# Start of an attention kernel reordered: own V tiles first, row means through DRAM, x in column halves on two DMA queues

## The chip, the cores and the metric

The kernel runs on all eight cores of one Trainium2 chip. Every core runs the same program on its own 1024 rows of the sequence, and no data goes between cores. The metric is the device time of the slowest core in microseconds (us), lower is better.

## What is computed

x is 8192 rows of 2048 columns, float32. The reference, cut:

```python
xn = _layernorm(x, axis=-1)
q, k, v = (proj(Wq), proj(Wk), proj(Wv))            # of xn: 16 heads of 128
scores = SOFTCAP * jnp.tanh(einsum('bhsd,bhtd->bhst', q, k) * SCALE / SOFTCAP)
allowed = (j <= i) & (i - j < 1024)
p = softmax(where(allowed, scores, min))
s = einsum('bsh,oh->bso', p @ v, Wo)
alpha = mean(abs(weight), axis=1)                    # one value per output column
bw = where(weight >= 0, 1.0, -1.0) * alpha
g = silu(einsum('bsi,oi->bso', xn, bw) + bias)
x = x + s * g
```

## The kernel before, in words

A core loads 2048 rows of x, its own 1024 and the 1024 ahead of them, in 16 tiles of 128 rows, the own rows first (`x_row`). Everything after that uses xn transposed, in `xn_fm`.

**The start (group 0).** For every x tile t: SyncE loads 1 MB into one of six buffers `xbuf`; VectorE takes statistics (L549 to L554, semaphore `x_mv`); GpSimd makes the reciprocal deviation and the shift and writes the normalised tile (L230, L232, L237, `xn_done`); TensorE transposes it in 16 pieces (`x_transpose`, L327, `xtr_mm` after each eight); ScalarE copies the two halves to `xn_fm` (`x_evict`, L483, `xev`). Between these transpositions TensorE computes the 20 projection tiles T0 to T19 of the first two heads, each worth 16 matmuls of 512 columns or 32 of 256: V tiles (`v_tile`, L345), K tiles (`k_tile`, L335), Q tiles (`q_tile`, L354). `block0` says which tile T is, `follow0` which transpositions follow it. A V tile reads two x tiles, a K tile four of one half, a Q tile four of the own rows; the V tiles wait for the copies of their own x tiles with `xev`. ScalarE evicts each projection tile (L511, L515, L508) in program order with the copies. `idle_run(n)` is n matmuls on zeros. The weights of V, K and Q come by GpSimd's DMA queue, converted to bf16 on the way; GpSimd issues them at fixed places among its normalisations.

**Groups 1 to 7.** TensorE computes the next two heads' 20 projection tiles, with one slot of attention of the previous group after each. VectorE also sums the absolute values of the gate weight (`nat`, one half of 128 rows at a time) into `asum`.

**Gate stage.** For each of four column blocks `ob`: the row sums have to reach all partitions as a 128x512 tile of means. VectorE writes four diagonal tiles (`diagonals`), TensorE multiplies them with a constant matrix (L449), and VectorE copies the result to `alpha_b` (L657). Then come eight gate tiles (L457), each scaled by `alpha_b` at its eviction (L671), with the bias added by GpSimd (L278), the tanh by ScalarE (L531). The attention of group 7 runs in the same slots, 9 a block.

**Output stage.** 32 tiles of the last projection (L470).

Of the kernel before, what the change touches and what calls it, by code (L numbers as in the profile page):

```python
# [14 lines left out]
D = 2048  # L15
# [15 lines left out]
    "ident_ld", "const_ld", "half_set", "idle_set", "act_set", "x_st", "x_mv", "x_rstd", "x_nmr", "xn_done", "xtr_mm", "xev",  # L31
    "ones_set", "proj_mm", "ev_act", "ev_dve", "s_mm", "tanh_done", "exp_done", "mask_done",
    "pv_mm", "rc_done", "norm_done", "o_tr", "abs_row", "abs_sum", "diag_set", "sgn_done", "bias_half", "u_done",
    "th_done", "z_done", "out_done", 
)
SEM_RINGS = {"x_ld": NXB, "w_ld": NW, "bias_ld": 4, "nat_ld": 1, "xr_ld": NXR, "y_st": NY}


def build_nc():
# [8 lines left out]
    wfr = nc.dram_tensor("wfr", [D, D], F32, kind="ExternalInput").ap()  # L48
    biasb = nc.dram_tensor("biasb", [128, D], F32, kind="ExternalInput").ap()
# [3 lines left out]
    meanh = nc.dram_tensor("meanh", [128, 128], F32, kind="ExternalInput").ap()  # L53
# [13 lines left out]
    meanm = nc.alloc_sbuf_tensor("meanm", [128, 128], F32)  # L67
# [19 lines left out]
    diag = nc.alloc_sbuf_tensor_at("diag", [128, 4, 128], F32, offset=at(k_fm[0]) + 6144)  # L87
# [36 lines left out]

    def follow0(T):
        if T == 0:
            return (2, 3)
        return (T + 3,) if T <= 12 else ()
# [40 lines left out]
    def prog_sync(e):  # L169
        for t in range(16):  # L170
            if t >= NXB:
                e.wait_ge(S["xn_done"], t - NXB + 1)
            e.dma_start(out=xbuf[t % NXB][:], in_=xs[x_row(t):x_row(t) + 128, :]).then_inc(R["x_ld"][t % NXB], 16)
        e.dma_start(out=bias0[:], in_=biasb[:, 0:512]).then_inc(R["bias_ld"][0], 16)
        def nat_load(k):

            if k >= 1:
                e.wait_ge(S["abs_row"], k)
            e.dma_start(out=nat[:], in_=wfr[(k // 2) * 128:(k // 2) * 128 + 128,
                                           (k % 2) * 1024:(k % 2) * 1024 + 1024]).then_inc(R["nat_ld"][0], 16)  # L180

        for U in range(32):
# [8 lines left out]
            if U >= 1:  # L191
# [27 lines left out]
    def prog_gpsimd(e):  # L219
# [5 lines left out]
        e.wait_ge(R["x_ld"][0], 16)  # L225
        load(w_v(0), wv[0])
        e.wait_ge(S["half_set"], 1)
        for t in range(16):
# [8 lines left out]
            e.tensor_scalar(xn_tm[:, t % NXT], xbuf[t % NXB][:], mv[:, t, 3:4], mv[:, t, 4:5],  # L237
                            ALU.mult, ALU.add).then_inc(S["xn_done"], 1)
# [34 lines left out]
        for ob in range(4):  # L273
            e.wait_ge(S["bias_half"], ob + 1)
            for tc in range(8):
                n = 8 * ob + tc
                e.wait_ge(S["ev_dve"], T_ffn(ob, 1 + tc) - 19)
# [6 lines left out]
            e.wait_ge(S["proj_mm"], T_ffn(ob, 8) + 1)  # L284
# [18 lines left out]
    def prog_tensor(e):  # L303
# [17 lines left out]
        def x_transpose(t):  # L321
            e.wait_ge(S["xn_done"], t + 1)
            if t >= 2:
                e.wait_ge(S["xev"], 2 * (t - 1))
            for half in range(2):
                for dk in range(8 * half, 8 * half + 8):
# [79 lines left out]
        idle_run(16)  # L406
        x_transpose(1)
        idle_run(4)
        for T in range(20):
            if T == 0:  # L410
                e.wait_ge(R["w_ld"][w_v(0) % NW], w_val(w_v(0)))
            if T == 2:
# [3 lines left out]
            a, i = block0(T)  # L416
            if a is None:
                q_tile(0, T, i % 2, i // 2)
            elif i < 2:
# [23 lines left out]
        e.wait_ge(S["const_ld"], 16 * 3)  # L443
        for ob in range(4):
            T = T_ffn(ob, 0)
            bank_free(T)
            e.wait_ge(S["diag_set"], ob + 1)
            for j in range(4):
                m = e.matmul(pr_ps[:, T % 2, j * 128:j * 128 + 128], meanm[:], diag[:, j], start=True, stop=True)  # L449
            m.then_inc(S["proj_mm"], 1)  # L450
            attention(7, 9 * ob)
            e.wait_ge(S["sgn_done"], 2 * (ob + 1))
            for tc in range(8):
                T = T_ffn(ob, 1 + tc)
# [5 lines left out]
                attention(7, 9 * ob + 1 + tc)  # L460
# [13 lines left out]
    def prog_scalar(e):  # L474
        e.dma_start(out=ident[:], in_=identh).then_inc(S["ident_ld"], 16)

# [3 lines left out]
        def x_evict(t):  # L480
            for half in range(2):
# [21 lines left out]
        for T in range(20):  # L503
            e.wait_ge(S["proj_mm"], T + 1)
            a, i = block0(T)
            if a is None:
                oc, qb = i % 2, i // 2
                e.copy(q_fm[0][:, oc, qb * 512:qb * 512 + 512], pr_ps[:, T % 2]).then_inc(S["ev_act"], 1)  # L508
            elif i < 2:
                j = 2 * ((a + 2) % 4) + i  # L510
                e.copy(v_aug[0][:, 2 * j:2 * j + 2, :, 0:128],  # L511
                       pr_ps[:, T % 2].rearrange("p (c h d) -> p c h d", c=2, h=2)).then_inc(S["ev_act"], 1)
            else:
                nb = (a + 2) % 4
                e.copy(k_fm[0][:, i - 2, nb * 512:nb * 512 + 512], pr_ps[:, T % 2]).then_inc(S["ev_act"], 1)  # L515
            for t in follow0(T):
                x_evict(t)
                if t == 8:

                    e.dma_start(out=tri[:], in_=trih).then_inc(S["const_ld"], 16)  # L520
                    e.dma_start(out=meanm[:], in_=meanh).then_inc(S["const_ld"], 16)
# [11 lines left out]
        for ob in range(4):  # L533
            for i in range(9):

                if i >= 2:
                    gate(8 * ob + i - 2)
                elif i == 0 and ob >= 1:
                    gate(8 * ob - 1)
                if 9 * ob + i < 18:  # L540
                    group(7, 9 * ob + i)
        gate(31)

    def prog_vector(e):
        e.memset(q_fm[0][:, 0, 0:512], 0.0).then_inc(S["idle_set"], 1)
        for t in range(16):
            e.wait_ge(R["x_ld"][t % NXB], 16 * (t // NXB + 1))
            for c in range(4):
                m = e.bn_stats(stats[:, t % 2, 6 * c:6 * c + 6], xbuf[t % NXB][:, 512 * c:512 * c + 512])  # L549
# [9 lines left out]
        e.wait_ge(S["xn_done"], 16)  # L559
# [9 lines left out]

        def diagonals(ob):  # L570
            for j in range(4):
                m = e.tensor_scalar(diag[:, j], ident[:], asum[:, 0, 4 * ob + j:4 * ob + j + 1], None, ALU.mult)
            m.then_inc(S["diag_set"], 1)
# [176 lines left out]
```

## Time and profile before

| | |
|---|---|
| Median of 3 runs | 964.73 us (963.43 to 965.52) |
| The profiled execution's own time | 963.08 us |
| Its span on the slowest core (core 6) | 961.5 us |
| Spans of the other seven cores | 959.3 to 961.0 us |
| TensorE busy | 937.8 us, 98% |
| ScalarE, VectorE, GpSimd busy | 37%, 37%, 12% |

The span runs from the first to the last instruction of a core; 1.6 us of the execution's time lie around it. Times in rows are from the start of the span. Busy time of TensorE is modelled from the matmuls' starts, so a busy share of 98% says that it hardly waits, not that it is at its peak.

### The profile page before, as it was taken

The page shows a single profiled execution, that of the slowest core. Times are in us where ns is not written, and L with a number is a line of the kernel's source. Part 1 is how long each engine was busy: PE and PEld are TensorE (multiplying, and loading weights), DVE is VectorE, ACT ScalarE, POOL GpSimd, SP SyncE. Part 2 cuts the span into 40 slices and gives each one's busy share as a digit, 9 for nine tenths or more (in the row PEclk, how much of TensorE's full clock was granted, in tenths as well). Part 3 has the DMA queues.
Part 4 walks back from the last instruction along what each step waited for, and adds up shares of the span by engine and source line. Part 5 has one row for each costly group of instructions (what it writes and reads, how often), then busy time and mean ns, then how long its engine had stood idle before and what let it go on. Part 6 is the DMA issues. An engine that isn't in the chain of part 4 may idle for free.

```text
span 961.5 us, 16307 instructions; the slowest of 8 cores (959.3 to 961.5 us)
## 1 busy us (share of the span) xinstructions
PE 937.8 (98%) x6384; PEld 577.9 (60%) x6492; DVE 352.6 (37%) x750; ACT 355.0 (37%) x374; POOL 117.7 (12%) x129
## 2 busy tenths in 40 slices
PE   7899999999999999999999999999999999999998
PEld 3566548755864785586578558656855554444443
DVE  3662023233332322333233333333335575443333
ACT  2355154534434443444444244435436651100000
POOL 4473000000000000000000000000003344420000
PEclk9799999999999999999999999999999999999999
DMA  9996084352334325143441615333042517559972
GB/s 236 301 292 131 1 153 78 59 107 50 73 72 94 73 51 121 49 73 72 94 72 34 118 49 93 72 77 68 6 83 56 94 24 163 88 96 225 226 210 77
DMA packets 40523, 98.75 MB, mean 103 GB/s; under 512 B 20224, under 2 KB 20480, under 8 KB 33280
## 3 DMA queue, kind: packets, MB, share of 16 engines
q0 software_dynamic: 5760, 41.95, 27.0%
q1 hardware_dynamic: 34112, 55.59, 21.0%
q8 instruction: 53, 0.87, 0.4%
q10 hardware_dynamic: 576, 0.17, 0.1%
q14 instruction: 22, 0.18, 0.1%
HBM read 127.05 MB, written 8.39 MB: 141 GB/s over the span
## 4 chain that ended last, share of the span: by engine, by line
PE 94%; DMA 2%; issue 1%; DVE 1%; ACT 1%; POOL 0%; SPq 0%; DVEq 0%; ACTq 0%; POOLq 0%
PE pr_ps L345 23%; PE pr_ps L335 23%; PE pr_ps L354 11%; PE pr_ps L470 11%; PE pr_ps L457 11%; PE o_ps L389 7%; PE s_ps L374 5%; DMA xbuf<-xs 2%; PE s_ps L377 1%; PE s_ps L327 1%; ACT xn_fm L483 0%; PE pr_ps L449 0%; DVE stats L549 0%; POOL xn_tm L237 0%; DVE om L685 0%
## 5 line engine op out<-in xcount | busy, mean ns | idle before, releaser
L492 ACT ACTIVATE s_ps<-s_ps 128x1024 f32<-128x1024 f32 x144 | 145.2, 1008 | 346.6 <-PE s_ps L374 193.9
L345 PE MATMUL pr_ps<-wring,xn_fm 128*128 128x256 bf16 x2048 | 238.4, 276 | 6.8 <-ACT xn_fm L483 3.6
L335 PE MATMUL pr_ps<-xn_fm,wring 128*128 128x512 bf16 x992 | 227.5, 379 | 1.7
L345 PEld LDWEIGHTS pr_ps<-wring,xn_fm 128*128 128x128 bf16 x2048 | 201.8, 99 | 39.4 <-issue 7.5
L335 PEld LDWEIGHTS pr_ps<-xn_fm,wring 128*128 128x128 bf16 x1024 | 99.2, 98 | 111.6
L498 ACT ACTIVATE ebuf<-s_ps 128x1024 bf16<-128x1024 f32 x144 | 147.5, 1025 | 21.2 <-ACT s_ps L492 0.8
L354 PE MATMUL pr_ps<-xn_fm,wring 128*128 128x512 bf16 x496 | 113.4, 379 | 0.8
L457 PE MATMUL pr_ps<-wring,xn_fm 128*128 128x512 bf16 x498 | 112.4, 379 | 0.9
L470 PE MATMUL pr_ps<-wring,o_fm 128*128 128x512 bf16 x501 | 110.1, 379 | 0.6
L621 DVE CAST k_fm<-pr_ps 128x512 bf16<-128x512 f32 x56 | 38.7, 692 | 181.3 <-PE pr_ps L335 181.3
L624 DVE CAST v_aug<-pr_ps 128x512 bf16<-128x512 f32 x56 | 38.7, 692 | 144.9 <-PE pr_ps L345 144.9
L470 PEld LDWEIGHTS pr_ps<-wring,o_fm 128*128 128x128 bf16 x512 | 50.1, 98 | 60.4
L457 PEld LDWEIGHTS pr_ps<-wring,xn_fm 128*128 128x128 bf16 x512 | 49.7, 98 | 58.1 <-issue 0.3
L354 PEld LDWEIGHTS pr_ps<-xn_fm,wring 128*128 128x128 bf16 x512 | 49.6, 98 | 57.8
L374 PE MATMUL s_ps<-q_fm,k_fm 128*128 128x512 bf16 (+3 forms) x254 | 72.9, 339 | 1.4
L389 PEld LDWEIGHTS o_ps<-v_aug,ebuf 128*128 128x128 bf16 x1152 | 67.9, 97 | 7.6 <-issue 1.4
L389 PE MATMUL o_ps<-v_aug,ebuf 128*128 128x129 bf16 x1152 | 70.6, 219 | 1.1 <-DVE ebuf L594 0.7
L549 DVE BATCH_NORM_STATS2 stats<-xbuf 128x6 f32<-128x512 f32 x64 | 39.6, 681 | 26.9 <-DMA xbuf<-xs 26.8
L685 DVE TENSOR_TENSOR om<-pr_ps,xn_fm 128x512 f32<-128x512 f32 x32 | 22.1, 692 | 60.5 <-PE pr_ps L470 60.5
L628 DVE CAST q_fm<-pr_ps 128x512 bf16<-128x512 f32 x28 | 19.4, 692 | 66.2 <-PE pr_ps L354 66.2
L278 POOL TENSOR_TENSOR ubuf<-ubuf,bias_sb 128x512 f32<-128x512 f32 x24 | 36.3, 1512 | 56.5 <-DVE ubuf L671 54.6
L671 DVE TENSOR_TENSOR ubuf<-pr_ps,alpha_b 128x512 f32<-128x512 f32 x32 | 22.1, 691 | 51.9 <-PE pr_ps L457 51.6
(48 smaller groups left out, 457.1 us busy)
## 6 DMA issues: line engine op xcount, KB each, us to landing
xbuf<-xs SPq DMA_DIRECT2D x16, 1024.0 KB, 17.2
nat<-wfr SPq DMA_DIRECT2D x32, 512.0 KB, 6.8
wring<-wv POOLq DMA_DIRECT2D x8, 1024.0 KB, 10.7
wring<-wk POOLq DMA_DIRECT2D x8, 1024.0 KB, 11.0
wring<-wq POOLq DMA_DIRECT2D x8, 1024.0 KB, 11.7
wring<-wf POOLq DMA_DIRECT2D x8, 1024.0 KB, 10.4
wring<-wo POOLq DMA_DIRECT2D x8, 1024.0 KB, 14.5
xr<-xs SPq DMA_DIRECT2D x32, 256.0 KB, 11.6
```

Of the source, the lines that this page charges most:

```text
L335: m = e.matmul(pr_ps[:, T % 2], w[:, dk, oc * 128:oc * 128 + 128], xn_fm[:, dk, nb * 512:nb * 512 + 512], start=(dk == 0), stop=(dk == 15))
L345: m = e.matmul(pr_ps[:, T % 2, c * 256:c * 256 + 256], xn_fm[:, dk, rows:rows + 128], w[:, dk], start=(dk == 0), stop=(dk == 15))
L354: m = e.matmul(pr_ps[:, T % 2], w[:, dk, oc * 128:oc * 128 + 128], xn_fm[:, dk, 1024 + nb * 512:1024 + nb * 512 + 512], start=(dk == 0), s ...
L374: m = e.matmul(bank[:, 0:cut], k_fm[p][:, h, (kc + s) * 128:(kc + s + 1) * 128], q_fm[p][:, h, q0:q0 + cut], start=True, stop=True)
L389: m = e.matmul(o_ps[:, j, 0:129], ebuf[:, 9 * qB + slot_of(c), j * 128:j * 128 + 128], v_aug[p][:, 4 * qB + c, h, 0:129], start=(c == j), ...
L457: m = e.matmul(pr_ps[:, T % 2], xn_fm[:, dk, 1024 + tc * 128:1024 + tc * 128 + 128], w_half(w_f(ob, dk // 8))[:, dk % 8], start=(dk == 0), ...
L470: m = e.matmul(pr_ps[:, T % 2], o_fm[:, dk, tc * 128:tc * 128 + 128], w_half(w_o(ob, dk // 8))[:, dk % 8], start=(dk == 0), stop=(dk == 15))
L492: e.activation(s_ps[:, b:b + 2], s_ps[:, b:b + 2], AF.Tanh, scale=float(SCALE / CAP)).then_inc(S["tanh_done"], 1)
L498: e.activation(ebuf[:, 2 * k:2 * k + 2], s_ps[:, b:b + 2], AF.Exp, scale=float(CAP)).then_inc(S["exp_done"], 1)
L549: m = e.bn_stats(stats[:, t % 2, 6 * c:6 * c + 6], xbuf[t % NXB][:, 512 * c:512 * c + 512])
L621: m = e.tensor_copy(k_fm[p][:, oc, nb * 512:nb * 512 + 512], pr_ps[:, T % 2])
L624: m = e.tensor_copy(v_aug[p][:, 2 * j:2 * j + 2, :, 0:128], pr_ps[:, T % 2].rearrange("p (c h d) -> p c h d", c=2, h=2))
```

## The change

It has three parts.

1. In the start, the tiles' order is V of the own rows (T0 to T3), K of the own rows (T4 to T7), Q (T8 to T11), then V and K of the other rows. Each of T0, T1 and T2 is followed by two transpositions, with three idle matmuls ahead of each; T3 to T10 by one each. The weights of K are issued after x tile 5 instead of 1, those of Q after 8 instead of 7.
2. x tiles are loaded as two halves of 1024 columns, the first from SyncE's queue and the second from ScalarE's (`x_load2`, inside `x_evict`). The normalisation is done by halves too, with the negated mean made by VectorE, so that GpSimd's shift (L232) is gone; TensorE waits for each half by itself.
3. The means: VectorE scales `asum`, SyncE stores it to a DRAM tensor `means` and loads it back four times, spread over all partitions, as `alpha[0..3]`. The diagonals, the matmuls on them and the copy to `alpha_b` are gone; a block has 8 slots. `nat` takes rows 16 apart, so that the store is plain.

```diff
     def follow0(T):
-        if T == 0:
-            return (2, 3)
-        return (T + 3,) if T <= 12 else ()
+        if T < 3:
+            return (2 * T + 2, 2 * T + 3)
+        return (T + 5,) if T <= 10 else ()
...
-            e.dma_start(out=xbuf[t % NXB][:], in_=xs[x_row(t):x_row(t) + 128, :]).then_inc(R["x_ld"][t % NXB], 16)
+            e.dma_start(out=xbuf[t % NXB][:, 0:1024],
+                        in_=xs[x_row(t):x_row(t) + 128, 0:1024]).then_inc(R["x_ld"][t % NXB], 16)
...
+        def alpha_load(ob):
+            row = means[32 * ob:32 * ob + 32].rearrange("p b -> (p b)")
+            e.dma_start(out=alpha[ob][:], in_=row.partition_broadcast(128)).then_inc(R["alpha_ld"][ob], 16)
...
+            if U == 26:
+
+                e.wait_ge(S["mean_set"], 1)
+                e.dma_start(out=means, in_=asum[:, 1]).then_inc(S["mean_st"], 16)
+                e.wait_ge(S["mean_st"], 16)
+                alpha_load(0)
...
-            e.tensor_scalar(mv[:, t, 4:5], mv[:, t, 0:1], mv[:, t, 3:4], -1.0, ALU.mult, ALU.mult).then_inc(
-                S["x_nmr"], 1)
-            e.wait_ge(S["x_nmr"], t + 1)
...
-            if t == 1:
+            for half in range(2):
+                c = slice(1024 * half, 1024 * half + 1024)
+                e.tensor_scalar(xn_tm[:, t % NXT, c], xbuf[t % NXB][:, c], mv[:, t, 4:5], mv[:, t, 3:4],
+                                ALU.add, ALU.mult).then_inc(S["xn_done"], 1)
+            if t == 5:
                 load(w_k(0), wk[0])
-            if t == 7:
+            if t == 8:
                 load(w_q(0), wq[0])
...
         x_transpose(0)
-        idle_run(16)
+        idle_run(14)
...
             for t in follow0(T):
+
+                if T < 3:
+                    idle_run(3)
                 x_transpose(t)
...
-            for j in range(4):
-                m = e.matmul(pr_ps[:, T % 2, j * 128:j * 128 + 128], meanm[:], diag[:, j], start=True, stop=True)
-            m.then_inc(S["proj_mm"], 1)
-            attention(7, 9 * ob)
...
         def x_evict(t):
+
+            if t + NXB < 16:
+                e.wait_ge(S["xn_done"], 2 * (t + 1))
+                x_load2(t + NXB)
             for half in range(2):
```

**TensorE at the start.** Of the kernel before, from the first projection tile T0 (L345) on; L327 are transpositions (16 a tile), L335 is a K tile:

```order
L345 MATMUL pr_ps<-wring,xn_fm 128x256 x32
L327 MATMUL s_ps<-ident,xn_tm 128x128 x32
L345 MATMUL pr_ps<-wring,xn_fm 128x256 x32
L327 MATMUL s_ps<-ident,xn_tm 128x128 x16
L335 MATMUL pr_ps<-xn_fm,wring 128x512 x16
L327 MATMUL s_ps<-ident,xn_tm 128x128 x16
L335 MATMUL pr_ps<-xn_fm,wring 128x512 x16
L327 MATMUL s_ps<-ident,xn_tm 128x128 x16
L345 MATMUL pr_ps<-wring,xn_fm 128x256 x32
```

The changed kernel from its T0 on, where L364 is the V tile, L346 the transposition, L329 the idle matmul and L354 the first K tile (T4):

```order
L364 MATMUL pr_ps<-wring,xn_fm 128x256 x32
L329 MATMUL o_ps<-q_fm 128x512 x3
L346 MATMUL s_ps<-ident,xn_tm 128x128 x16
L329 MATMUL o_ps<-q_fm 128x512 x3
L346 MATMUL s_ps<-ident,xn_tm 128x128 x16
L364 MATMUL pr_ps<-wring,xn_fm 128x256 x32
L329 MATMUL o_ps<-q_fm 128x512 x3
L346 MATMUL s_ps<-ident,xn_tm 128x128 x16
L329 MATMUL o_ps<-q_fm 128x512 x3
L346 MATMUL s_ps<-ident,xn_tm 128x128 x16
L364 MATMUL pr_ps<-wring,xn_fm 128x256 x32
```

The pattern goes on to T3. Two transpositions, and so two x tiles, now stand ahead of each of T1, T2 and T3, where before a K tile (T2, T3) could run on four x tiles.

**ScalarE at the start.** The changed kernel, from its eviction of T0 (L537) on; L509 are the copies of transpositions, L491 the second-half loads:

```order
L537 CAST v_aug<-pr_ps 128x4x128
L491 DMA xbuf_45<-xs 128x1024
L509 COPY xn_fm<-s_ps 128x8x128 x2
L491 DMA xbuf_46<-xs 128x1024
L509 COPY xn_fm<-s_ps 128x8x128 x2
L537 CAST v_aug<-pr_ps 128x4x128
```

Two pairs of copies now stand between the evictions of successive V tiles at three places, and a DMA issue ahead of each pair. Before, the same engine had two pairs only between T0 and T1 and one pair in every other gap:

```order
L511 CAST v_aug<-pr_ps 128x4x128
L483 COPY xn_fm<-s_ps 128x8x128 x4
L511 CAST v_aug<-pr_ps 128x4x128
L483 COPY xn_fm<-s_ps 128x8x128 x2
L515 CAST k_fm<-pr_ps 128x512
L483 COPY xn_fm<-s_ps 128x8x128 x2
```

## Rows read from the trace of the kernel before

**Rows 1.** Spans and granted clocks of the cores: the slowest.

```profile
core 6: 961.5 us, clock 0.994
```

**Rows 2.** The page, the chain that ended last, shares by engine.

```profile
PE 94%; DMA 2%; issue 1%; DVE 1%; ACT 1%; POOL 0%; SPq 0%; DVEq 0%; ACTq 0%; POOLq 0%
```

**Rows 3.** Core 6, busy times in the gate stage's window.

```profile
core 6: us, PE busy (x) PEld busy (x) DVE busy (x) ACT busy (x) POOL busy (x), PEclk, DMA share, GB/s
...
714.90:846.20 131.30, 129.71 (x725) 66.34 (x737) 69.37 (x125) 55.34 (x67) 51.15 (x40) 1.00 0.46 84
```

**Rows 4.** Timeline of TensorE, core 6: start, duration, line, count, idle before.

```profile
23.97 5.32 PE L345 MATMUL pr_ps<-wring,xn_fm 128*128 128x256 bf16 x32 [3.20 <-DMA wring<-wv]
29.12 1.06 PE L327 MATMUL s_ps<-ident,xn_tm 128*128 128x128 bf16 x16
...
35.84 6.53 PE L345 MATMUL pr_ps<-wring,xn_fm 128*128 128x256 bf16 x32 [1.72 <-ACT xn_fm L483]
...
58.22 3.65 PE L345 MATMUL pr_ps<-wring,xn_fm 128*128 128x256 bf16 x32 [1.87 <-ACT xn_fm L483]
61.70 1.06 PE L327 MATMUL s_ps<-ident,xn_tm 128*128 128x128 bf16 x16
62.81 3.40 PE L335 MATMUL pr_ps<-xn_fm,wring 128*128 128x512 bf16 x15
```

**Rows 5.** Timeline of ScalarE, core 6, between T4 and T5.

```profile
55.54 0.59 ACT L511 CAST v_aug<-pr_ps 128x512 bf16<-128x512 f32 x1 [1.97 <-PE pr_ps L345]
56.03 1.93 ACT L483 COPY xn_fm<-s_ps 128x1024 bf16<-128x1024 bf16 x2
```

**Rows 6.** Timeline of TensorE, core 5: T0, two transpositions, T1, and T6.

```profile
25.48 6.57 PE L345 MATMUL pr_ps<-wring,xn_fm 128*128 128x256 bf16 x32 [3.64 <-DMA wring<-wv]
31.88 1.95 PE L327 MATMUL s_ps<-ident,xn_tm 128*128 128x128 bf16 x32
36.53 3.65 PE L345 MATMUL pr_ps<-wring,xn_fm 128*128 128x256 bf16 x32 [2.70 <-ACT xn_fm L483]
...
61.07 3.19 PE L335 MATMUL pr_ps<-xn_fm,wring 128*128 128x512 bf16 x14
```

**Rows 7.** Timeline of TensorE, core 1: T1.

```profile
34.93 5.32 PE L345 MATMUL pr_ps<-wring,xn_fm 128*128 128x256 bf16 x32 [2.70 <-ACT xn_fm L483]
```

**Rows 8.** Core 6, a window inside T1; columns as in Rows 3.

```profile
35.00:40.00 5.00, 4.16 (x20) 3.02 (x21) 4.39 (x9) 0.70 (x1) 2.31 (x3) 0.50 0.98 316
```

**Rows 9.** DMA queues, 24 to 27 us: packets, MB, share; q0 GpSimd's, q1 SyncE's.

```profile
q0 software_dynamic: 45, 0.37, 72.3%
q1 hardware_dynamic: 42, 0.34, 33.5%
```

**Rows 10.** DMA queues, 34 to 50 us, x loads (8 KB rows) alone.

```profile
q1 hardware_dynamic: 739, 5.37, 98.5%
```

**Rows 11.** DMA queues, 846 to 961 us: SyncE's loads and stores of 2 KB rows.

```profile
q1 hardware_dynamic: 8064, 14.68, 42.6%
```

**Rows 12.** DMA queues, 220 to 228 us: one `nat` load (4 KB rows) alone.

```profile
q1 hardware_dynamic: 144, 0.52, 28.2%
...
nat<-wfr SPq DMA_DIRECT2D x1, 512.0 KB, 4.8
```

**Rows 13.** Timeline of core 6: VectorE on x tiles 3 and 12, GpSimd on 3.

```profile
26.36 2.47 DVE L549 BATCH_NORM_STATS2 stats<-xbuf 128x6 f32<-128x512 f32 x4 [6.65 <-DMA xbuf<-xs]
...
30.77 2.05 POOL L237 TENSOR_SCALAR xn_tm<-xbuf,mv 128x2048 bf16<-128x2048 f32 x1 [0.17 <-POOL mv L232]
...
64.74 2.47 DVE L549 BATCH_NORM_STATS2 stats<-xbuf 128x6 f32<-128x512 f32 x4 [5.47 <-DMA xbuf<-xs]
```

**Rows 14.** DMA issues, 0 to 90 us: count, KB, us to landing.

```profile
wring<-wq POOLq DMA_DIRECT2D x1, 1024.0 KB, 15.5
```

**Rows 15.** Timeline of TensorE, core 6, at the third block of the gate.

```profile
785.94 1.05 PE L449 MATMUL pr_ps<-diag,meanm 128*128 128x128 f32 x8
786.84 3.62 PE L457 MATMUL pr_ps<-wring,xn_fm 128*128 128x512 bf16 x15
791.18 2.21 PE L389 MATMUL o_ps<-v_aug,ebuf 128*128 128x129 bf16 x36 [0.73 <-DVE ebuf L594]
```

More of the change, by code:

```diff
@@ L48, in build_nc @@
     wfr = nc.dram_tensor("wfr", [D, D], F32, kind="ExternalInput").ap()
+    means = nc.dram_tensor("means", [128, 16], F32, kind="Internal").ap()
     biasb = nc.dram_tensor("biasb", [128, D], F32, kind="ExternalInput").ap()
@@ L178, in nat_load @@
                 e.wait_ge(S["abs_row"], k)
-            e.dma_start(out=nat[:], in_=wfr[(k // 2) * 128:(k // 2) * 128 + 128,
-                                           (k % 2) * 1024:(k % 2) * 1024 + 1024]).then_inc(R["nat_ld"][0], 16)
+            e.dma_start(out=nat[:], in_=wfr.rearrange("(p b) d -> b p d", b=16)[
+                k // 2, :, (k % 2) * 1024:(k % 2) * 1024 + 1024]).then_inc(R["nat_ld"][0], 16)
         for U in range(32):
@@ L196, in prog_sync @@
                         transpose=True).then_inc(S["o_tr"], 16)
+            if U == 26:
[3 more added lines that the diff above has]
+                alpha_load(0)
             if U == 27:
+                for ob in range(1, 4):
+                    alpha_load(ob)
                 for ob in range(1, 4):
@@ L321, in x_transpose @@
         def x_transpose(t):
-            e.wait_ge(S["xn_done"], t + 1)
             if t >= 2:
@@ L415, in prog_tensor @@
                 e.wait_ge(R["w_ld"][w_q(0) % NW], w_val(w_q(0)))
[L416 to L419, printed above, removed]
+            kind, a, i = tile0(T)
+            if kind == "q":
+                q_tile(0, T, i, a)
+            elif kind == "v":
                 e.wait_ge(S["xev"], 8 * a + 4 * i + 4)
@@ L459, in prog_tensor @@
                 m.then_inc(S["proj_mm"], 1)
-                attention(7, 9 * ob + 1 + tc)
+                attention(7, 8 * ob + tc)
         e.wait_ge(S["o_tr"], 16 * 32)
@@ L474, in prog_scalar, with x_load2 @@
     def prog_scalar(e):
+        def x_load2(t):
+            e.dma_start(out=xbuf[t % NXB][:, 1024:2048],
+                        in_=xs[x_row(t):x_row(t) + 128, 1024:2048]).then_inc(R["x_ld2"][t % NXB], 16)
+        x_load2(0)
         e.dma_start(out=ident[:], in_=identh).then_inc(S["ident_ld"], 16)
+        for t in range(1, NXB):
+            x_load2(t)
         e.wait_ge(S["idle_set"], 1)
@@ L504, in prog_scalar @@
             e.wait_ge(S["proj_mm"], T + 1)
[L505 to L510, printed above, removed]
+            kind, a, i = tile0(T)
+            nb = (a + 2) % 4
+            if kind == "q":
+                e.copy(q_fm[0][:, i, a * 512:a * 512 + 512], pr_ps[:, T % 2]).then_inc(S["ev_act"], 1)
+            elif kind == "v":
+                j = 2 * nb + i
                 e.copy(v_aug[0][:, 2 * j:2 * j + 2, :, 0:128],
@@ L533, in prog_scalar @@
         for ob in range(4):
[L534 to L541, printed above, removed]
+            for i in range(8):
+                if 8 * ob + i >= 1:
+                    gate(8 * ob + i - 1)
+                if 8 * ob + i < 18:
+                    group(7, 8 * ob + i)
         gate(31)
```

93 lines of the change are left out of this document (38 added, 55 removed).

## The prediction

> **What bounds the kernel now.** I read the cores first, since the slowest sets the time: core 6, at a mean granted clock of 0.994 [rows 1]. Then the chain that ended last: 94% of it is TensorE [rows 2]. So a change pays only where it removes TensorE work or where TensorE waits. The windows say where that is: in the gate stage TensorE is busy 129.71 of 131.30 us [rows 3], so there it can only gain by work taken away. The timeline of TensorE shows the other place, the start: it stands 3.20 us ahead of T0, 1.72 ahead of T1, 1.87 ahead of T5, and T1 takes 6.53 us where the same form takes 3.65 at T5 [rows 4]. From T6, at 62.81, it runs on without a gap to speak of. I therefore measure the start by one mark: six projection tiles and nine transpositions done, which the kernel before reaches at 62.81 on core 6 and at 61.07 on core 5 [rows 4, 6]. What remains behind the mark is the same work in both kernels: 14 tiles and 7 transpositions.
>
> **Prices.** A tile costs 3.5 us at the full clock (58.22 to 61.70, [rows 4]). An idle matmul costs 0.22 (15 of that shape in 3.40, [rows 4]). A transposition of an x tile costs 0.9 to 1.0 (1.95 for two, [rows 6]). ScalarE: cast 0.5, a pair of copies 1.93, started 0.07 after the tile's end; the next V tile starts 0.26 after the pair [rows 4, 5].
>
> **The means (part 3).** Four groups of diagonal matmuls go. One holds TensorE from 785.94 to 786.84, so 0.9 each [rows 15] and 3.6 in all. Behind the third one TensorE waits 0.73 us for the masks of the last attention unit [rows 15], because only one gate tile stands between the last scores' slot and the values that need them besides the short diagonal slot. With 8 slots a block two full tiles stand there, 3.5 us where 0.9 stood, so this wait goes too: 4.3 us together. The added work lies beside TensorE: the store is issued at slot 15 of group 7, and the first scaled eviction comes after five more projections and a gate tile, over 17.5 us of matmuls alone. A load of 512 KB lands in 4.8 us in a quiet stretch [rows 12] and one of 1 MB in 15.5 us in the most crowded [rows 14]; store and first broadcast are far smaller, so I take two of 5 us and charge nothing. At the upper end, 31 us, the first eviction would come 13 us late. The other three broadcasts have a whole block more. VectorE loses 16 diagonal operations and four copies; it isn't the bound, so that counts nothing. The changed rows of `nat` are as long as before: nothing.
>
> **The order of the start (part 1).** What used to happen once now happens three times: a V tile that needs two x tiles transposed behind the previous one. Core 5 shows it with its x tiles ready: T0's matmuls end at 31.88, when two transpositions start, and T1 begins at 36.53, 4.65 us later [rows 6]. That is ScalarE's chain: cast 0.5 and two pairs of copies, 3.9, with 0.3 of hand-over, and TensorE has nothing to do in it but 1.9 us of transposing. In the change three idle matmuls stand ahead of each transposition. They delay the first one by 0.65, past the end of the cast, so the chain grows to about 5.3. Three rounds of tile and chain: 3 x (5.3 + 3.5) = 26.4 us from the end of T0 to the end of T3, then 0.9, T4, 0.9, T5 = 8.8. Less the one transposition that is done early (0.9), the mark is reached 34.3 us after T0's end. T0 itself waits for its weights, as before, and its end differs by core: 29.12 on core 6, 31.88 on core 5 [rows 4, 6]. That gives 63.4 on core 6 and 66.2 on core 5. Before, the late T0 of core 5 did no harm, since the x tiles set the pace then; now each core's T0 sets it. Slowest against slowest: 66.2 - 62.8 = +3.4 us.
>
> **Does the data hold this pace?** An x tile is normalised 6.5 us after its landing (26.36 to 32.82, [rows 13]), a little less in the change, which drops one GpSimd operation, and by halves TensorE can start on the first. With K's weights gone from the early traffic, x tiles 3, 5 and 7 come earlier than they are needed: x loads alone move 5.37 MB in 16 us, 2.9 us a tile, and beside a weight load they keep about a third of the engines [rows 9, 10]. I estimate tile 3 at 24 us, two before its 26.36, and the next at 3.0 to 3.5 each: 5 near 31 and 7 near 38. Normalised at 31, 37 and 44, they meet transpositions that start at about 32, 41 and 49 on core 6. K's weights are issued after x tile 5, near 38, and land 15.5 us later [rows 14], 53, for a T4 at 56 to 59. Tile 12 landed at 64.7 before, with three weight loads ahead of it [rows 13]; the same bytes are ahead of it now. Tile 11 is the tightest: landing near 63, normalised near 69.5, needed when T6 ends at 68 on core 6 and 71 on core 5. So at most 1 to 2 us, on cores that are not the slowest: nothing.
>
> **Two queues (part 2).** Packets of the two queues alternate while both have work: 45 against 42 in 3 us [rows 9]. If a third queue takes its turn but brings 4 KB instead of 8, the x loads keep their bytes a turn. The Trainium skill ("DMA: Bandwidth & Descriptors", section "Issuing engines are not separate DMA queues") says that transfers issued by several engines run on the same 16 DMA engines and interleave, and that this saves only issue time. The trace agrees as far as it goes, with two queues sharing 100% of the engines between them [rows 9]; by that rule part 2 is worth nothing, as I also take it below. The price of a 4 KB row is bounded by 2.9 us a MB at 8 KB [rows 10] and, at 2 KB, 42.6% of 115 us for 14.68 MB = 3.3 [rows 11]; a lone 4 KB load shows 28.2% of 8 us for 0.52 MB = 4.3 [rows 12], which I read as latency of a transfer that has nothing to overlap with. I take 3.0, no loss. ScalarE's DMA issues stand in its queue ahead of copies that wait for TensorE anyway.
>
> **The clock.** On core 6 T1 ran in a stretch granted 0.50, the 1.2 GHz level [rows 8], after TensorE had only transposed and waited since 29.12. After the same wait of 2.70 us behind two transpositions T1 took 3.65 us on core 5 and 5.32 on core 1 [rows 6, 7]; after 1.87 behind one, T5 took 3.65 [rows 4]. The change makes three such waits of about 2.2 us each behind 0.9 of transposing. One cold tile costs 1.8 (5.32 - 3.5) to 2.9 (6.4 - 3.5, core 5's T0 up to 31.88, [rows 6]). I count one of three on the slowest core, 1.8.
>
> **The sum:** -4.3 + 3.4 + 1.8 = +0.9 us. Against the profiled execution, 963.08 + 0.9 = 964.0; that execution lay 1.65 under the median of the runs, so the median comes to 965.6. What this measurement can tell from no change is about 0.2%, 1.9 us.
>
> **The rivals.**
> - Slower, by the clock. If the waits of two or three rounds each bring TensorE down, and the slowest core has the dear kind, the start costs 3.4 + 2 x 2.9 = 9.2 up to 12.1, the whole +4.9 to +7.8: 969.6 to 972.5. It decides (over 1.9) from two cold tiles on, at 1.8 each: +2.7, 967.4. For it: cores 1 and 6 lost T1 to it, and T0 is cold on both cores shown. Against it: the idle matmuls. Chance 0.28.
> - Faster: the chain is shorter than I take it. If the idle matmuls delay nothing (4.65 a round) and no clock falls, and T0 ends on all cores as on core 6, the mark is at 29.1 + 3 x 8.15 + 7.9 = 61.5, -1.3; with -4.3 that is -5.6: 959. With T0 as late as on core 5 it is +1.5 - 4.3 = -2.8: 961.9. For it: the 4.65 is measured. Against it: the program's order puts 0.65 ahead. Chance 0.25.
> - Slower, by 4 KB rows. At 4.3 us a MB tile 11 would land 12 x 1.4 = 17 us later, with 1 to 3 us of slack: +15 in all, 980. Chance 0.06.
> - The x halves change nothing of the time: that is in my forecast.
>
> **How the numbers follow.** My forecast, one cold tile or none on the slowest core, has 0.41: -0.9 with none, +0.9 with one at 1.8, +2.0 at the dear price, so that all but its upper edge lies within 0.2%. The faster rival gives 0.25, the two slower ones 0.34. The range reaches down to the faster case with a late T0 and a little beyond, 961.0, and up to the milder and middle clock cases, 970.0; it leaves out the extreme ends, together 2 in 10.
>
> **What would show it.** In the changed profile: no diagonal matmuls, no wait ahead of the last values, a gate stage of 127.0 us. In the start: T1, T2, T3 each 5.3 us behind the end of the tile ahead, released by ScalarE's copies and not by GpSimd or a DMA; T4 without a wait for K's weights; the mark at 63 to 68. Wrong would be: waits of VectorE for x after 45 us that TensorE feels, a T0 that starts at another time than before, or a granted clock under 1 through most of 30 to 56 us.

## The result: 0.9% slower, and the profile after

The changed kernel took 973.25 us (median, 971.33 to 973.98) beside 964.80 for the kernel before on the same chip: a ratio of 1.0089, 95% interval 1.0077 to 1.0102, or +8.5 us. The forecast was 965.6, its range 961.0 to 970.0: wrong, and too low by 7.6 us. The profiled execution took 973.70, 10.6 above that of before. Some executions in the rounds below were in a slower state of the chip (985 to 1153 us instead of 958 to 974), and every median, difference and ratio is of the others alone. Its slowest and fastest core, and then the shares of the page's chain:

```profile
core 6: 972.1 us, clock 0.993
core 7: 966.2 us, clock 0.988
```

```profile
PE 92%; DMA 6%; DVE 1%; issue 1%; ACT 0%; POOL 0%; ACTq 0%; DVEq 0%; POOLq 0%
```

Core 6 is the slowest again [rows 1], but the DMA share of the chain has gone from 2% [rows 2] to 6%. The span has two parts. Up to the first scores, which core 6 starts at 120.81 before and at 135.54 after, it lost 14.7 us. Behind them it gained 4.1 (840.7 before, 836.6 after). So the gain of the means came, and the start lost over three times as much.

The gate stage, core 6, columns as in [rows 3]; then TensorE's timeline around its third block, and the one wait of the stage:

```profile
729.20:856.00 126.80, 126.32 (x712) 62.67 (x710) 62.33 (x109) 54.58 (x66) 51.33 (x41) 1.00 0.44 93
```

```profile
792.02 3.62 PE L471 MATMUL pr_ps<-wring,xn_fm 128*128 128x512 bf16 x16
795.47 0.59 PE L393 MATMUL s_ps<-q_fm,k_fm 128*128 128x512 bf16 x2
795.90 2.21 PE L408 MATMUL o_ps<-v_aug,ebuf 128*128 128x129 bf16 x36
...
829.13 3.18 PE L471 MATMUL pr_ps<-wring,xn_fm 128*128 128x512 bf16 x14 [0.48 <-DVE wring L599]
```

The stage is 4.2 us shorter (127.1 from its first to its last row; before 131.3, [rows 3]). No diagonal matmul is left, and the last values (L408) begin without the 0.73 of [rows 15]. New are 0.48 us ahead of a weight block whose signs VectorE makes late. The store of the means landed after 4.6 us, its loads after 3 to 7.

The start of core 6, TensorE, to be read against [rows 4]:

```profile
27.37 4.97 PE L364 MATMUL pr_ps<-wring,xn_fm 128*128 128x256 bf16 x32 [4.65 <-DMA wring<-wv]
...
37.43 3.65 PE L364 MATMUL pr_ps<-wring,xn_fm 128*128 128x256 bf16 x32 [1.95 <-ACT xn_fm L509]
...
44.20 0.61 PE L346 MATMUL s_ps<-ident,xn_tm 128*128 128x128 bf16 x8 [0.48 <-POOL xn_tm L256]
46.77 5.32 PE L364 MATMUL pr_ps<-wring,xn_fm 128*128 128x256 bf16 x32 [1.96 <-ACT xn_fm L509]
...
57.88 5.07 PE L364 MATMUL pr_ps<-wring,xn_fm 128*128 128x256 bf16 x32 [1.96 <-ACT xn_fm L509]
...
63.68 3.62 PE L354 MATMUL pr_ps<-xn_fm,wring 128*128 128x512 bf16 x16
...
80.25 0.61 PE L346 MATMUL s_ps<-ident,xn_tm 128*128 128x128 bf16 x8 [3.97 <-POOL xn_tm L256]
81.43 1.01 PE L346 MATMUL s_ps<-ident,xn_tm 128*128 128x128 bf16 x8 [0.57 <-POOL xn_tm L256]
82.23 4.85 PE L354 MATMUL pr_ps<-xn_fm,wring 128*128 128x512 bf16 x16
```

T0 starts 3.4 us later than before, two of T1 to T3 take over 5 us where 3.5 is the price at the full clock, and at 80.25 stands a wait that the kernel before doesn't have: TensorE waits for x tile 11. Its end is VectorE's wait for the second half of that tile; below it the loads issued up to 90 us, which stand against [rows 14]:

```profile
76.01 1.29 DVE L573 BATCH_NORM_STATS2 stats<-xbuf 128x6 f32<-128x512 f32 x2 [7.31 <-DMA xbuf<-xs]
```

```profile
xbuf<-xs SPq DMA_DIRECT2D x16, 512.0 KB, 21.4
xbuf<-xs ACTq DMA_DIRECT2D x16, 512.0 KB, 26.6
...
wring<-wv POOLq DMA_DIRECT2D x1, 1024.0 KB, 18.3
```

That half was issued by ScalarE at 44.13 and landed 31.8 us later, at 75.9. SyncE issued the first half of the same tile at 44.13 too, and it landed after 20.4, at 64.5. The median of all second halves is 26.6, of the first 21.4. And the queues between 30 and 40 us, when only x is loaded:

```profile
DMA packets 705, 2.59 MB, mean 259 GB/s; under 512 B 75, under 2 KB 75, under 8 KB 704
## 3 DMA queue, kind: packets, MB, share of 16 engines
q1 hardware_dynamic: 352, 1.29, 51.8%
q10 hardware_dynamic: 352, 1.29, 44.4%
```

Both queues have work, the 16 engines are busy 96% of the time, and yet they move 259 GB/s, where one queue of 8 KB rows moved 5.37 MB in 16 us, 336 GB/s [rows 10].

### The profile page after: what moved, and what is told of

It is laid out like the page before. It is cut to its first block, busy times and chain, and to the rows that moved or that the text cites. A ratio compares the mean times of both kernels' runs of the same rounds, so it can differ in the third digit from the quotient of the medians.

```text
span 972.1 us, 16412 instructions; the slowest of 8 cores (966.2 to 972.1 us)
## 1 busy us (share of the span) xinstructions
PE 945.2 (97%) x6476; PEld 575.8 (59%) x6476; DVE 346.6 (36%) x747; ACT 355.2 (37%) x374; POOL 118.4 (12%) x129
## 4 chain that ended last, share of the span: by engine, by line
PE 92%; DMA 6%; DVE 1%; issue 1%; ACT 0%; POOL 0%; ACTq 0%; DVEq 0%; POOLq 0%
PE pr_ps L364 22%; PE pr_ps L354 22%; PE pr_ps L484 11%; PE pr_ps L373 11%; PE pr_ps L471 11%; PE o_ps L408 7%; PE s_ps L393 5%; DMA xbuf<-xs 4%; DMA wring<-wv 2%; PE s_ps L396 1%; PE s_ps L346 1%; ACT xn_fm L509 0%; POOL xn_tm L256 0%; DVE wring L599 0%; DVE stats L573 0%
## 5 line engine op out<-in xcount | busy, mean ns | idle before, releaser
L364 PE MATMUL pr_ps<-wring,xn_fm 128*128 128x256 bf16 x2048 | 238.1, 276 | 10.5 <-ACT xn_fm L509 5.9
L354 PE MATMUL pr_ps<-xn_fm,wring 128*128 128x512 bf16 x1024 | 232.2, 380 | 0.0
L364 PEld LDWEIGHTS pr_ps<-wring,xn_fm 128*128 128x128 bf16 x2048 | 201.7, 99 | 43.5 <-issue 11.4
L354 PEld LDWEIGHTS pr_ps<-xn_fm,wring 128*128 128x128 bf16 x1024 | 99.4, 98 | 112.7 <-issue 1.6
L373 PE MATMUL pr_ps<-xn_fm,wring 128*128 128x512 bf16 x512 | 114.6, 379 | 0.0
L393 PE MATMUL s_ps<-q_fm,k_fm 128*128 128x512 bf16 (+3 forms) x288 | 80.7, 344 | 0.0
L408 PEld LDWEIGHTS o_ps<-v_aug,ebuf 128*128 128x128 bf16 x1152 | 68.0, 97 | 6.7 <-issue 0.3
L408 PE MATMUL o_ps<-v_aug,ebuf 128*128 128x129 bf16 x1152 | 70.6, 219 | 0.0
L678 DVE TENSOR_TENSOR ubuf<-pr_ps,alpha 128x512 f32<-128x512 f32 x32 | 22.1, 691 | 58.6 <-PE pr_ps L471 58.5
## 6 DMA issues: line engine op xcount, KB each, us to landing
xbuf<-xs SPq DMA_DIRECT2D x16, 512.0 KB, 21.4
xbuf<-xs ACTq DMA_DIRECT2D x16, 512.0 KB, 26.6
```

The costliest lines, as they stand in the source:

```text
L354: m = e.matmul(pr_ps[:, T % 2], w[:, dk, oc * 128:oc * 128 + 128], xn_fm[:, dk, nb * 512:nb * 512 + 512], start=(dk == 0), stop=(dk == 15))
L364: m = e.matmul(pr_ps[:, T % 2, c * 256:c * 256 + 256], xn_fm[:, dk, rows:rows + 128], w[:, dk], start=(dk == 0), stop=(dk == 15))
L373: m = e.matmul(pr_ps[:, T % 2], w[:, dk, oc * 128:oc * 128 + 128], xn_fm[:, dk, 1024 + nb * 512:1024 + nb * 512 + 512], start=(dk == 0), s ...
L393: m = e.matmul(bank[:, 0:cut], k_fm[p][:, h, (kc + s) * 128:(kc + s + 1) * 128], q_fm[p][:, h, q0:q0 + cut], start=True, stop=True)
L408: m = e.matmul(o_ps[:, j, 0:129], ebuf[:, 9 * qB + slot_of(c), j * 128:j * 128 + 128], v_aug[p][:, 4 * qB + c, h, 0:129], start=(c == j), ...
```

## The experiments

All differences are of medians against the kernel before in the same rounds. A ratio is worked out on its own from the same executions and can lie up to 0.0006 from the quotient of the two medians; its 95% interval says what is clear. Three terms had to be told apart: the means, the order, the halves on two queues.

**The means alone.** The start is left as before (order, whole x tiles, GpSimd's shift), only part 3 stays. Against the changed kernel:

```diff
-        if T < 3:
-            return (2 * T + 2, 2 * T + 3)
-        return (T + 5,) if T <= 10 else ()
+        if T == 0:
+            return (2, 3)
+        return (T + 3,) if T <= 12 else ()
...
-            e.dma_start(out=xbuf[t % NXB][:, 0:1024],
+            e.dma_start(out=xbuf[t % NXB][:],
```

> The kernel before with the means through DRAM alone: start, order, x loads and normalisation as before. Sum from the changed kernel's trace, where the part behind the start is 4.1 us shorter: 960.6 +-1, faster than before by 0.4%. If the store and the broadcasts only were free because the rest was late, or the new rows of the gate weight cost: 963 or more.

959.63 beside 963.67: 0.9958 (0.9946 to 0.9971), -4.0 us. The term of -4.3 holds.

**Whole x tiles, new order.** Means and order, with x in 8 KB rows from SyncE's queue alone (the normalisation still by halves):

```diff
-            e.dma_start(out=xbuf[t % NXB][:, 0:1024],
-                        in_=xs[x_row(t):x_row(t) + 128, 0:1024]).then_inc(R["x_ld"][t % NXB], 16)
+            e.dma_start(out=xbuf[t % NXB][:],
+                        in_=xs[x_row(t):x_row(t) + 128, :]).then_inc(R["x_ld"][t % NXB], 16)
...
-        for t in range(1, NXB):
-            x_load2(t)
```

> The changed kernel with each x tile loaded by one 1 MB transfer with 8 KB rows from SyncE's queue; order of tiles, idle matmuls, weight issues, normalisation by halves and means as in the changed kernel. Rows theory (4 KB rows move x at 259 GB/s where 8 KB rows moved 337): x runs at about 335 GB/s alone again, the wait ahead of the 12th transposition on the slowest core goes, and about 6 to 8 us come back: 965 to 967. Queue theory (the second halves on ScalarE's queue lag behind): the same here. Order theory (three V tiles each behind two transpositions, with cold clocks, is what costs, and the loads do not matter): 971 to 973, with x at 335 GB/s.

968.20 beside 963.67: 1.0047 (1.0033 to 1.0060), +4.5, between the two ranges that were expected. So the halves on two queues cost 3.9 of the 8.5, and the order 8.6 on top of the means. Its slowest core is core 1; TensorE's timeline there, and a window of 5 us in its T1:

```profile
37.85 5.32 PE L363 MATMUL pr_ps<-wring,xn_fm 128*128 128x256 bf16 x32 [2.01 <-ACT xn_fm L498]
...
48.36 5.32 PE L363 MATMUL pr_ps<-wring,xn_fm 128*128 128x256 bf16 x32 [2.12 <-ACT xn_fm L498]
```

```profile
38.00:43.00 5.00, 5.00 (x32) 3.85 (x31) 4.58 (x13) 0.00 (x0) 4.73 (x7) 0.66 1.01 316
```

The granted clock in T1 is 0.66, so it stood at the 1.2 GHz level for most of the tile and at 2.4 for the rest; 5.32 us instead of 3.65. Over the eight cores 18 of the 24 tiles T1 to T3 are like that, on core 1 all three. No tile waits for x behind 60 us on any core.

**Idle matmuls where the wait is.** The same kernel, with the idle matmuls moved behind the transpositions, and five more of them behind the second:

```diff
-                if T < 3:
-                    idle_run(3)
                 x_transpose(t)
+                if T < 3:
+                    idle_run(3 + 5 * (t % 2))
```

> The kernel with whole x tiles in the new order (968.2), with the idle matmuls moved: none ahead of the transpositions, three between the two and eight behind the second one, so that they fill TensorE's wait ahead of T1, T2 and T3. Clock theory (the three V tiles run in part at 1.2 GHz because of that wait, 5.32 us instead of 3.65): all three at 3.65, and with the chain 0.6 shorter a round, 5 to 7 us less: 961 to 963. If the order costs by the chain alone: about 2 us less, 966, with tiles of 5.32 still.

961.64 beside 963.62: 0.9978 (0.9969 to 0.9987), -2.0, and so 6.5 better than with the three ahead. Core 0 (its slowest), from the end of T0, and a window in T1:

```profile
33.14 1.06 PE L345 MATMUL s_ps<-ident,xn_tm 128*128 128x128 bf16 x16
34.04 0.81 PE L328 MATMUL o_ps<-q_fm 128*128 128x512 bf16 x3
34.68 1.06 PE L345 MATMUL s_ps<-ident,xn_tm 128*128 128x128 bf16 x16
35.58 1.89 PE L328 MATMUL o_ps<-q_fm 128*128 128x512 bf16 x8
37.79 3.65 PE L363 MATMUL pr_ps<-wring,xn_fm 128*128 128x256 bf16 x32 [0.33 <-ACT xn_fm L498]
...
46.04 3.65 PE L363 MATMUL pr_ps<-wring,xn_fm 128*128 128x256 bf16 x32 [0.44 <-ACT xn_fm L498]
```

```profile
38.00:41.00 3.00, 3.00 (x30) 2.67 (x28) 2.83 (x7) 0.00 (x0) 2.73 (x4) 1.00 0.94 336
```

All 24 tiles take 3.65 us, at a granted 1.00 in this window, and on each core T1 starts 4.65 behind the end of T0 instead of 5.0 to 5.3.

**No idle matmuls in the start's rounds.** This splits the 6.5 into the delay of the chain and the clock:

```diff
-                if T < 3:
-                    idle_run(3)
                 x_transpose(t)
```

> The kernel with whole x tiles in the new order (968.2), without the idle matmuls ahead of transpositions 2 to 7. The chain from a V tile's end to the next goes from 5.3 to 4.65 us, 2 us less in all: 966.3. If the idle matmuls kept any of these tiles warm, up to 1.7 us more a tile come on top: 968 to 970.

965.21 beside 963.62: 1.0013 (1.0004 to 1.0022), +1.6. The chain is 4.65 again, 18 of 24 tiles are still at 5.3. So the three matmuls ahead of a transposition made no difference to the count of cold tiles; without them the kernel is 2.9 faster, a little more than expected. Three rounds of 0.6 are 1.8 of that; the rest I take for chance: T0 ended 1.1 us earlier on the core that is last at the first scores (core 1 in both). Filling the wait is worth the other 3.6.

**One queue with halves, two queues with whole tiles**, both in the new order, against the kernel with whole tiles:

```diff
+            e.dma_start(out=xbuf[t % NXB][:, 1024:2048],
+                        in_=xs[x_row(t):x_row(t) + 128, 1024:2048]).then_inc(R["x_ld2"][t % NXB], 16)
```

```diff
-        for t in range(16):
+        for t in range(0, 16, 2):
...
+        for t in range(1, NXB, 2):
+            x_load2(t)
```

> The changed kernel with both halves of each x tile issued from SyncE, one behind the other: 4 KB rows, one queue. Rows theory: x alone at about 260 GB/s and 971 to 974, as the changed kernel. Queue theory: x at 335 GB/s and 965 to 967, as with whole tiles. Order theory: 971 to 973 whatever the rate.

> The changed kernel with whole x tiles (8 KB rows), the even ones from SyncE's queue and the odd ones from ScalarE's. Rows theory: x alone at about 335 GB/s, 965 to 967. Queue theory: about 260 GB/s, or tiles out of step, 970 or more. Taking turns packet by packet, x would have two turns of 8 KB to one of the weights, so V's weights would land some 3 us later than in the kernel with whole tiles on one queue.

968.83 (1.0056, 1.0042 to 1.0070) and 970.48 (1.0071, 1.0057 to 1.0084) beside 963.67. Against whole tiles on one queue that is +0.6, within the intervals, and +2.3; together, in the changed kernel, +3.9. The first fits neither range that was expected of it, the second that of the queue theory. So in this order 4 KB rows alone cost nothing that is clear, and the second queue costs 3.3 with halves and 2.3 with whole tiles. The new order is slow itself in its first 60 us and may hide part of it, so I asked the same in the old order.

**The same three in the old order.** With the means, the old order and the halved normalisation: the changed kernel's halves on two queues; halves on SyncE's queue alone; whole tiles on two queues; and whole tiles on SyncE's queue, where only the halved normalisation is left of part 2:

```diff
-            e.tensor_scalar(xn_tm[:, t % NXT], xbuf[t % NXB][:], mv[:, t, 3:4], mv[:, t, 4:5],
-                            ALU.mult, ALU.add).then_inc(S["xn_done"], 1)
+            for half in range(2):
+                c = slice(1024 * half, 1024 * half + 1024)
+                e.tensor_scalar(xn_tm[:, t % NXT, c], xbuf[t % NXB][:, c], mv[:, t, 4:5], mv[:, t, 3:4],
+                                ALU.add, ALU.mult).then_inc(S["xn_done"], 1)
```

> The kernel with the means through DRAM and the old order of the start (959.6 with whole tiles and whole normalisation), plus the column halves on two queues and the normalisation by halves. If the halves cost what they cost in the new order (973.2 against 968.2 with whole tiles, some 4 us), by x tiles that come later than TensorE wants them: 963 to 965. If they cost only because the new order needs x tiles sooner: 959 to 960.5. If halves help by starting transpositions earlier: under 959.

> Old order, means through DRAM, halves of each x tile both from SyncE's queue. With halves on two queues this was 966.7, with whole tiles and whole normalisation 959.6. Rows theory (short rows alone slow the loads): 964 to 967. Queue theory (two queues with short rows slow x, or hold a second half back, while one queue does not): 960 to 961.5.

> Old order, means through DRAM, whole tiles with 8 KB rows, even ones on SyncE's queue and odd ones on ScalarE's. Rows theory: 959 to 961. Queue theory, if a second queue alone is the harm, whatever the rows: 963 or more, with x tiles coming in pairs or out of turn and V's weights later.

> Old order, means through DRAM, whole tiles on one queue, but the normalisation by halves and the negated mean on VectorE. Every theory of the loads: nothing lost, 959 to 960, perhaps 0.5 less for transpositions that start on the first half. If the two GpSimd operations or the added VectorE one cost: 961 or more.

| x in the old order | ratio (95%) | us against before |
|---|---|---|
| halves, two queues | 1.0031 (1.0020 to 1.0042) | +3.1 |
| halves, one queue | 1.0000 (0.9990 to 1.0011) | +0.1 |
| whole, two queues | 0.9990 (0.9980 to 1.0000) | -1.1 |
| whole, one queue | 0.9947 (0.9932 to 0.9962) | -5.0 |

The last, 959.58 beside 964.58, has the lowest ratio of the study, though its interval overlaps that of the means alone. From it the second queue costs 3.9, the 4 KB rows 5.1 and both 8.1 (the first line is from other rounds than the rest). The two middle lines came out as the rows theory and the queue theory said, so both costs are there; the first line lies above its range of 963 to 965. Two sets of rows say how. First the x loads alone, 34 to 50 us: whole tiles, halves on one queue (core 7 of each), and halves on two queues (core 3; columns as in [rows 10]):

```profile
q1 hardware_dynamic: 737, 5.38, 98.9%
```

```profile
q1 hardware_dynamic: 1267, 4.61, 97.6%
```

```profile
q1 hardware_dynamic: 653, 2.38, 50.0%
q10 hardware_dynamic: 658, 2.39, 45.6%
```

336 GB/s against 288: 4 KB rows take 3.5 us a MB, not 3.0. Over the eight cores it is 330 to 338 against 285 to 301, and halves on two queues move no less, 299 to 309. Second, beside the load of V's weights, 24 to 27 us: whole, halves, and whole on two queues:

```profile
q0 software_dynamic: 46, 0.32, 67.7%
q1 hardware_dynamic: 43, 0.35, 39.1%
```

```profile
q0 software_dynamic: 54, 0.40, 76.3%
q1 hardware_dynamic: 53, 0.21, 24.4%
```

```profile
q0 software_dynamic: 37, 0.28, 52.3%
q1 hardware_dynamic: 33, 0.20, 27.2%
q10 hardware_dynamic: 32, 0.20, 24.0%
```

In each, the queues move about the same number of packets, whatever is in them. Halve the row and x moves 0.21 MB where it moved 0.35; add a queue and the weights move 0.28 where they moved 0.32. The Trainium skill ("DMA: Bandwidth & Descriptors", section "Queues, rings and completion order") has each DMA engine go round the queues that have work, packet by packet, and 46 to 43, 54 to 53 and 37 to 33 to 32 agree. TensorE feels the one at T1 and the other at T0. Core 7, whole and then halves on one queue; then core 2 with two queues, the slowest core of each:

```profile
31.74 1.95 PE L341 MATMUL s_ps<-ident,xn_tm 128*128 128x128 bf16 x32
36.39 5.32 PE L359 MATMUL pr_ps<-wring,xn_fm 128*128 128x256 bf16 x32 [2.70 <-ACT xn_fm L492]
```

```profile
31.08 1.06 PE L344 MATMUL s_ps<-ident,xn_tm 128*128 128x128 bf16 x16
40.37 1.01 PE L344 MATMUL s_ps<-ident,xn_tm 128*128 128x128 bf16 x8 [8.24 <-POOL xn_tm L254]
...
43.81 5.21 PE L362 MATMUL pr_ps<-wring,xn_fm 128*128 128x256 bf16 x32 [1.25 <-ACT xn_fm L495]
```

```profile
29.84 5.97 PE L359 MATMUL pr_ps<-wring,xn_fm 128*128 128x256 bf16 x32 [3.79 <-DMA wring<-wv]
```

With halves x tile 3 comes 8.24 us late for its transposition on core 7, and on the eight cores T1 begins 7.5 to 12.7 us behind T0's end instead of 4.6 to 5.1. With two queues V's weights come late: they land 18.8 to 19.8 us after their issue instead of 15.9 to 16.7, and T0 starts at 27.5 to 29.8 on the eight cores instead of 25.2 to 26.0. The delay stays: on core 2 T4 starts at 55.04, on core 7 with one queue at 51.14. The first tiles' loads are all issued by 4 us in that kernel, so this lateness doesn't come from ScalarE's place in its program; whether that place adds something later, no run separates.

**Two tries at a better version.** Idle matmuls in the old order (12 ahead of T0, 7 behind each of the first two transpositions), and 12 ahead of T0 in the new order with the waits filled. The first against the means alone, the second against that filled kernel:

```diff
-        idle_run(4)
+        idle_run(12)
...
                 x_transpose(t)
+                if T == 0:
+                    idle_run(7)
```

```diff
-        idle_run(4)
+        idle_run(12)
```

> Old order, whole x tiles, means through DRAM (959.6), with idle matmuls in the two waits at which the old start goes cold: twelve instead of four behind the second transposition, ahead of T0, and seven behind transposition 2 and 3 each. Clock theory: T0 and T1 at 3.65 instead of 5.3 to 6.5. T1's end is then 1.7 to 2.9 us earlier, and since x tiles 4 and 5 come at their own pace, part of that is lost again: 957.5 to 958.8. If x sets the pace altogether: 959.6.

> New order, whole tiles, idle matmuls behind the transpositions (961.9), and twelve instead of four idle matmuls ahead of T0. Clock theory: in the new order the end of T0 sets all that follows, so a T0 of 3.65 instead of 5.0 to 6.4 shows in full, 1.5 to 2.5 less: 959.5 to 960.5, where the same fill gave nothing in the old order, whose pace x sets.

The first took 959.87 beside 963.62 (0.9957, 0.9944 to 0.9970), -3.7: no gain over the -4.0 of the means alone, though T1 is warm on all eight cores and T0 on six. The second took 963.58 beside 964.58 (0.9996, 0.9984 to 1.0007), -1.0: a gain over -2.0 was expected and none came, with T0 warm on four cores of eight. In both TensorE then waits for x, and on the slowest cores the tile behind that wait is cold: T2 on three cores of the first, T7 on core 4 of the second. Core 6 of the first, then the slowest core, 4, of the second:

```profile
36.24 3.65 PE L360 MATMUL pr_ps<-wring,xn_fm 128*128 128x256 bf16 x32 [0.21 <-ACT xn_fm L495]
41.25 1.05 PE L342 MATMUL s_ps<-ident,xn_tm 128*128 128x128 bf16 x16 [1.36 <-POOL xn_tm L252]
```

```profile
69.90 0.61 PE L345 MATMUL s_ps<-ident,xn_tm 128*128 128x128 bf16 x8 [2.95 <-POOL xn_tm L255]
71.08 0.81 PE L345 MATMUL s_ps<-ident,xn_tm 128*128 128x128 bf16 x8 [0.57 <-POOL xn_tm L255]
71.68 5.13 PE L353 MATMUL pr_ps<-xn_fm,wring 128*128 128x512 bf16 x16
```

In the second TensorE now reaches x tile 11 before it is there, even with whole tiles.

## Why the prediction was wrong, step by step

**The means, -4.3: right.** Alone they gave -4.0; the gate stage was forecast at 127.0 and is 127.1. The 0.48 behind the late signs wasn't foreseen.

**The order, +3.4: the chain right, T0's part short.** T1 begins 5.3 behind T0's end on cores 1, 5, 6 and 7, as forecast; on the others it is 5.4 to 8.4, since halves of x tile 3 came late there. "T0 itself waits for its weights, as before" failed in the changed kernel: it starts at 25.3 to 29.6, before at 24.0 to 26.1. V's weights landed 17.6 to 20.2 us after their issue instead of 15.3 to 16.2: on core 6 they moved 15 packets from 10 to 17 us, where before it was 51.

**The clock, "I count one of three on the slowest core, 1.8": wrong.** 17 of the 24 tiles were cold, two or three on nearly every core, and three on the slowest core with whole x tiles. The price of one (5.32 against 3.65, 1.7) was right, the count was not: the one warm row behind 2.70 [rows 6] had an equal and cold counterpart [rows 7], and I let the idle matmuls decide, which stand ahead of the transpositions and not in the wait. The rival with two or three cold tiles described it: 3.4 + 3 x 1.7 - 4.3 = +4.2, where the new order with whole tiles measured +4.5. Three cold tiles cost 5.0 on a core, but filling the waits gave back only 3.6, since the core that was then the slowest had a T0 that ended 1.6 us later (33.1, not 31.5). The faster rival, a chain of 4.65 and no cold tile, is the kernel with the filled waits: it had -2.8 for a late T0, and -2.0 was measured. But that needs idle matmuls that the change doesn't have.

**Two queues, "I take 3.0, no loss": wrong, and the larger miss.** A term of nothing should have been +3.9. The turns of x came out as I had them: from 20 to 23 us, beside the weights, the two x queues moved 0.30 MB together, where one moved 0.33 (the two shares in [rows 9] that I read as 100% add to 105.8). Two things failed.

First, the price of a 4 KB row. In the new order, where x is alone (30 to 40 us), 8 KB rows on one queue moved 329 to 344 GB/s over the eight cores, 4 KB rows on one queue 274 to 299, and on two 259 to 277. Core 6's 259 is 3.9 us a MB instead of 3.0. That lies between the bounds of 3.3 [rows 11] and 4.3 [rows 12], of which I had put the upper down to latency. The rival's +15 took the upper bound for all 12 tiles.

Second, the second queue itself. Rows of 4 KB on one queue cost only 0.6 in this order; the other 3.3 came with the second queue. T0 starts later (25.3 to 29.6, with one queue 24.5 to 26.5), and the second halves fall behind: in the first 10 us ScalarE's queue, which also carries the constant `ident` in short rows, had moved 0.66 MB and SyncE's 1.25, and the two halves of tile 11 landed 11.4 us apart. "ScalarE's DMA issues stand in its queue ahead of copies that wait for TensorE anyway" missed that they also stand behind earlier copies: on core 6 those of tiles 8, 10 and 12 came 1.9, 2.1 and 4.3 us after their buffers were free. What each of these is worth, no run separates.

The Trainium skill's rule that I cited ("DMA: Bandwidth & Descriptors", section "Issuing engines are not separate DMA queues") says that a second issuing engine saves issue time only; that it saved no more is borne out, but "by that rule part 2 is worth nothing" isn't: with 8 KB rows the second queue cost 3.9 in the old order and 2.3 in the new one.

**"Does the data hold this pace?": wrong.** The pace was taken a little fast to begin with: 5.37 MB in 16 us is 3.0 us a MB and 3.1 a tile, not 2.9. Tile 11 was to land near 63 and to cost "at most 1 to 2 us". Its second half landed at 75.9 on core 6 and cost 4.5 us of wait and 1.2 for a cold T7; on six of the eight cores TensorE waited 2.2 to 4.8 us behind 60 us. The two cores without the wait (1 and 7) were the fastest, 967.2 and 966.2. K's weights did come without a wait at T4.

On core 6 the mark can be settled. T5 ends at 71.77; less the early transposition it is 70.9 where I had 63.4. T0's end is 3.1 later (32.2, not 29.1), two cold tiles give 3.1, and 1.2 are the waits for halves between the transpositions, such as the 0.48 at 44.20: 7.4 of the 7.5. Behind the mark come the 5.7 at tile 11; 0.9 of the 14.7 I can't place.

**The sum.** -4.0 for the means, +8.6 for the order with its cold tiles, +3.9 for halves on two queues: +8.5. I had -4.3, +5.2 and 0. Within the 8.6, filling the waits gives back 3.6 and the place of the idle matmuls 2.9; what is left, 2.1, I take for the chain by itself, less what the halved normalisation saves (some 1.0 in the old order, from two kernels of different rounds whose intervals overlap).

**Open.** Why rows of 4 KB move less than rows of 8 KB with the engines as busy: no run here shows where in a transfer the time goes. Whether a second queue lowers the rate of 4 KB rows as well: in the new order two queues moved less than one (259 to 277 against 274 to 299 GB/s), in the old order no less (299 to 309 against 285 to 301). Why the 4 KB rows cost 5.1 in the old order and only 0.6 in the new one is argued from its slower start and not shown. Why T1 is cold on one core and warm on another after the same wait is open too.

## What to carry to other kernels

Price a split transfer at both of its costs: its rate alone, and its bytes per turn beside every other queue, since a smaller row gives the bandwidth to whoever shares the engines. When a wait recurs on TensorE, count the tiles behind it as cold (here 17 or 18 of 24) unless something fills the wait itself; idle matmuls ahead of the work that precedes the wait only added their length here. Where the data only just keeps pace with the work, a faster engine gains nothing: look at when the next tile's data lands before making TensorE reach it sooner.

## What the hardware showed that I hadn't expected

- Behind waits of 2.0 to 2.2 us, which follow two transpositions, 18 of 24 tiles took about 5.3 us (granted 0.66 over 5 us of one); with 0.3 to 0.4 us of waiting, and idle matmuls in the rest, all 24 took 3.65.
- Rows of 4 KB instead of 8 on one queue: 288 GB/s instead of 336 with the 16 engines as busy (97.6% and 98.9%), and 0.21 MB instead of 0.35 in 3 us beside a weight load.
- A second queue with the same rows made the kernel 3.9 us slower: three queues took turns at 37, 33 and 32 packets, and V's weights landed after 18.8 to 19.8 us instead of 15.9 to 16.7.
- Of two halves of one x tile that are needed together, the one issued by ScalarE took 26.6 us to land and SyncE's 21.4 (medians of core 6); on all eight cores ScalarE's took longer.
